# A token tower on one Trainium2 core: high/low splits for every expert unit, and a new SBUF layout

## The chip, the cores and the metric

The kernel runs on one core of a Trainium2 chip. The number that counts is the device time of one execution in microseconds (us). Five engines work side by side, each with its own program in order: TensorE (PE in the profile; its weight loads are PEld), VectorE (DVE), ScalarE (ACT), GpSimd (POOL) and SyncE (SP), which only issues DMAs here. They meet at semaphores.

## The reference

```python
h = jnp.take(w, x, axis=0)                                   # 16 x 128 tokens, width 128
h = h + attention(layernorm(h))                              # distance-softmax attention, head 64
x = layernorm(h)
leaf = leaf_probs(x)                                         # soft tree of depth 3: 8 experts
hid = gelu(einsum('nd,edh->neh', x, w1) + b1)                # 8 experts, 128 -> 512
y = einsum('neh,ehd->ned', hid, w2) + b2                     # 512 -> 128
h = h + einsum('ned,ne->nd', y, leaf)
```

The experts are by far the largest part: 2048 tokens times 8 experts times two matrix products.

## The kernel before

The tokens go in 4 groups of 512 (`g` or `n`, 0 to 3). In a group each expert is cut into two **units** (`u`, 0 to 15), each of 256 hidden channels. A unit is: `up` on TensorE (into the PSUM tile `hid[u % 2]`), GELU on ScalarE (into `g_full[u % 2]`), a split of the result into a high part `g_hi` and a low part `g_lo`, and `down` on TensorE (into `y[e % 2]`). The split lets products of float32 accuracy be made of three products in the cheaper type fp32r: high times high, high times low weight, and low times high. So `up` and `down` of a split unit are six matmuls of 512 columns each. The high part is a copy with rounding, on ScalarE (line 496) or on VectorE (line 670), by the table `hi_on_act`; the low part is always a subtraction on VectorE (line 672), with both inputs in SBUF. `down` starts when the high part is there and waits once more, behind its first four matmuls, for the low part (line 932).

Two units of each group but the last, 9 and 10, are handled in another way: `in_whole` keeps their GELU result unsplit in `g_whole`, and `down` multiplies it in plain float32 with the raw weights (line 925), two matmuls that the profile shows as four records. These units have no split.

The order is written out by hand as a loop over steps `s` of a group on each engine. On TensorE step `s` issues `up(s + 2)`, then a piece of the attention of the next group (transposed scores at 5, probabilities turned at 8, their product with the values at 9, `attend`), then `down(s)`. On VectorE step `s` issues the mixing of a finished expert into the sum (`mix`, line 682, at even steps), pieces of the next group's attention (at 8 the copy of the turned probabilities, line 618; at 9 `attend` and `moments`, lines 626 to 585; at 11 `normalize`, line 591), and `split(s + 2)`. In group 0 VectorE also rounds the weight tiles 12 to 15 (line 697, tiles 14 and 15 at step 7). GpSimd adds each mixed expert (line 376) and, in group 0 only, computes the low parts of the weight tiles (`weights_low`, line 369: tiles 14 and 15 at steps 8 and 9), the power that gives the inverse deviation (line 360) and the gathers of the group after next.

The engines' queues are in order. So a wait on VectorE holds whatever stands behind it, and a `down` that waits for its low part holds every later `up`.

Of the kernel before, what the change touches and what calls it, by code (L numbers as in the profile page):

```python
# [6 lines left out]
def bass_lm_tower_kernel(  # L7
# [22 lines left out]
    f32r = mybir.dt.float32r  # L30
    i32 = mybir.dt.int32
    ALU = mybir.AluOpType
    ACT = mybir.ActivationFunctionType
    AX = mybir.AxisListType

    P = 128
    NB, S = x.shape
    D = tok_w.shape[1]
    HD = wq.shape[0]
    E, _, HID = w1.shape  # L40
    NODES = rw.shape[0]
    GB = 4
    G = NB // GB
    N = GB * S
    KT = HID // P
    UT = 2
# [3 lines left out]
    VQ = HD + D  # L50
    LN_EPS = 1e-5
    LAM_MIN = 0.001
    ROWS = NODES + E + E * KT
    assert S == P and D == P and N * 4 == 2048 and UPE == 2 and 2 * HD == P

# [6 lines left out]
    with ctx:  # L62
        def sb(name, shape, dt=f32):
            return ctx.enter_context(nc.sbuf_tensor(name, shape, dt))
# [14 lines left out]
        lam = sb("lam", [P, 6])  # L79
        warm = sb("warm", [P, 1])  # L80
        neg_half = sb("neg_half", [P, GB])
        w1_raw = sb("w1_raw", [P, E, HID])
        w2_raw = sb("w2_raw", [P, E, KT, D])
        w1_hi = sb("w1_hi", [P, E, HID], f32r)
        w1_lo = sb("w1_lo", [P, E, HID], f32r)
        w2_hi = sb("w2_hi", [P, E, KT, D], f32r)
        w2_lo = sb("w2_lo", [P, E, KT, D], f32r)


        stats = [sb("stats_attn", [P, GB, 6]), sb("stats_ffn", [P, GB, 6])]  # L90
# [15 lines left out]
        rinv = sb("rinv", [P, GB])  # L106
        prob_t = sb("prob_t", [P, N])
        x_t = sb("x_t", [P, N])
        x_hi = sb("x_hi", [P, N], f32r)
        x_lo = sb("x_lo", [P, N], f32r)  # L110
        z = sb("z", [P, GB, NODES])
        th = sb("th", [P, GB, NODES])
        side = sb("side", [P, GB, NODES, 2])
        leaf2 = sb("leaf2", [P, GB, 2, 2])
        leaf3 = sb("leaf3", [P, 4, 2, GB])
        leaf_t = sb("leaf_t", [E * GB, S])
        leaf_bc = sb("leaf_bc", [P, E, N])
        g_full = sb("g_full", [P, 2, UT * N])
        g_hi = sb("g_hi", [P, HS, UT * N], f32r)
        g_lo = sb("g_lo", [P, HS, UT * N], f32r)  # L120
        g_whole = sb("g_whole", [P, 2, UT * N])
        acc = sb("acc", [P, N])
        part = sb("part", [P, 2, N])

        hid = [ctx.enter_context(nc.psum_tensor(f"hid{i}", [P, UT * N], f32)) for i in range(2)]
        y = [ctx.enter_context(nc.psum_tensor(f"y{i}", [P, N], f32)) for i in range(2)]
# [87 lines left out]
        def b1_t(e, k):  # L214
            c = NODES + E + e * KT + k
            return small_t[:, c:c + 1]
# [40 lines left out]

        def in_whole(g, u):  # L260
            return g < G - 1 and u in (9, 10)

        def hi_on_act(g, u):
            return u not in ((1, 6, 8, 15) if g < G - 1 else (1, 6, 9, 10, 15))

        SPLIT_UNITS = [(g, u) for g in range(G) for u in range(U) if not in_whole(g, u)]
        ACT_UNITS = [(g, u) for g, u in SPLIT_UNITS if hi_on_act(g, u)]
        DVE_UNITS = [(g, u) for g, u in SPLIT_UNITS if not hi_on_act(g, u)]

        def lows_up_to(i):  # L270

            return len([1 for g, u in SPLIT_UNITS if g * U + u <= i])

        def wait_high(engine, g, u):
            alike, done = (ACT_UNITS, g_hi_act) if hi_on_act(g, u) else (DVE_UNITS, g_hi_dve)
            engine.wait_ge(done, alike.index((g, u)) + 1)

        def whole_g(u):
            return g_whole[:, u % 2, :]


        DVE_TILES = 2
# [138 lines left out]
        def _(act):  # L421
# [57 lines left out]
            def gelu(g, u):  # L479
                e, kp, i = u // UPE, u % UPE, g * U + u  # L480
                for t in range(UT):
                    act.wait_ge(up_done, i * UT + t + 1)
                    if t == 0 and in_whole(g, u):
                        if g > 0:
                            act.wait_ge(down_done, i - U + 1)
                    elif t == 0 and i >= 2:
                        act.wait_ge(g_lo_done, lows_up_to(i - 2))
                    to = whole_g(u) if in_whole(g, u) else g_full[:, u % 2, :]
                    last = nc.scalar.activation(to[:, t * N:(t + 1) * N], hid[u % 2][:, t * N:(t + 1) * N], ACT.Gelu,  # L489
                                                bias=b1_t(e, kp * UT + t))  # L490
                last.then_inc(gelu_done, 1)
                if not in_whole(g, u) and hi_on_act(g, u):
                    act.wait_ge(gelu_done, i + 1)
                    if i >= HS:
                        act.wait_ge(down_done, i - HS + 1)
                    nc.scalar.activation(g_hi[:, u % HS, :], g_full[:, u % 2, :], ACT.Copy).then_inc(g_hi_act, 1)  # L496
# [63 lines left out]
        def _(dve):  # L560
# [99 lines left out]
                                  side[:, :, 3:7, :], ALU.mult).then_inc(leaf3_ready, 1)  # L660

            def split(g, u):
                if in_whole(g, u):
                    return
                i = g * U + u
                if not hi_on_act(g, u):
                    dve.wait_ge(gelu_done, i + 1)
                    if i >= HS:
                        dve.wait_ge(down_done, i - HS + 1)
                    dve.tensor_copy(g_hi[:, u % HS, :], g_full[:, u % 2, :]).then_inc(g_hi_dve, 1)  # L670
                wait_high(dve, g, u)
                dve.tensor_tensor(g_lo[:, u % HS, :], g_full[:, u % 2, :], g_hi[:, u % HS, :].bitcast(f32),  # L672
                                  ALU.subtract).then_inc(g_lo_done, 1)
# [70 lines left out]
            for g in range(G):  # L744
                n = g + 1
                for s in range(U):
                    c = whole(n) if n < G else None
                    if s == 0 and g > 0:
                        leaves(g)
                        mix(g - 1, E - 1)  # L750
                    if s == 2 and g > 0:
                        finish(g - 1)
                    if g == 0 and s == 2:
                        weights_high((12, 13))
                    if g == 0 and s == 7:
                        weights_high((14, 15))
                    if s == 3:
                        mix(g, 0)
                    if s % 2 == 0 and s > 2 and s != 10:
                        mix(g, s // 2 - 1)  # L760
                    if c:
                        if s == 1 and g > 0:
                            normalize(0, c)
                        if s == 4:
                            queries(c)
                        if s == 5:
                            query_norms(c)
                            shifts(c)
                        if s == 8:
                            probs_turned(c)  # L770
                        if s == 9:
                            attend(c)
                            moments(1, c)
                        if s == 11:
                            normalize(1, c)
                        if s == 13:
                            input_low(c)
                        if s == 15:
                            router_bias(n)
                    if n + 1 < G and s == 15:  # L780
                        moments(0, whole(n + 1))
                    if s + 2 < U:
                        split(g, s + 2)
                    elif c:
                        split(n, s + 2 - U)
                    if s == 9:
                        mix(g, 4)
                    if g == 0 and s == 0:
                        normalize(0, c)
# [19 lines left out]
        def _(pe):  # L809
# [101 lines left out]
            def down(g, u):  # L911
                e, kp, i = u // UPE, u % UPE, g * U + u
                dst = y[e % 2][:, :]
                if in_whole(g, u):
                    pe.wait_ge(gelu_done, i + 1)
                else:
                    wait_high(pe, g, u)
                if g == 0 and kp == 0:
                    weights_split(2 * e + 1)
                if kp == 0 and e != 1 and (g > 0 or e >= 2):  # L920
                    pe.wait_ge(mixed, g * E + e - 1)
                if in_whole(g, u):
                    for t in range(UT):
                        k = kp * UT + t
                        last = mm(dst, w2_raw[:, e, k, :], whole_g(u)[:, t * N:(t + 1) * N], start=k == 0, stop=k == KT - 1)  # L925
                    last.then_inc(down_done, 1)
                    return
                for t in range(UT):
                    k = kp * UT + t
                    mm(dst, w2_hi[:, e, k, :], g_hi[:, u % HS, t * N:(t + 1) * N], start=k == 0, stop=False)  # L930
                    mm(dst, w2_lo[:, e, k, :], g_hi[:, u % HS, t * N:(t + 1) * N], start=False, stop=False)  # L931
                pe.wait_ge(g_lo_done, lows_up_to(i))
                for t in range(UT):
                    k = kp * UT + t
                    last = mm(dst, w2_hi[:, e, k, :], g_lo[:, u % HS, t * N:(t + 1) * N], start=False, stop=k == KT - 1)  # L935
                last.then_inc(down_done, 1)
# [127 lines left out]
```

## Time and profile before

| | |
|---|---|
| median of 3 runs | 236.47 us (236.32 to 236.49) |
| the profiled execution's own time | 236.39 us |
| its span, first to last instruction | 234.6 us |
| mean granted clock of TensorE | 0.996 of full |
| PE busy | 219.6 us (94%) |
| DVE busy | 173.9 us (74%) |
| ACT busy | 170.0 us (72%) |
| POOL busy | 92.2 us (39%) |

The span is the profiled execution without 1.8 us around it. Group 0's experts begin at about 29 us; one group takes 52.8 us after that. Shares are means over stages: an engine at 74% can still be the late one in some steps.

### The profile page before, as it was taken

To read this page: it belongs to the slowest core of one execution; us is meant where nothing else is said; L and a number is where in the kernel's file an instruction comes from. 1 tells how busy PE (TensorE), PEld (TensorE's weight loads), DVE (VectorE), ACT (ScalarE), POOL (GpSimd) and SP (SyncE) were. 2 spreads that over 40 slices of the span, in tenths; PEclk is the share of its full clock that TensorE was granted. 3 is DMA by queue.
4 is the path that set the end of the run, shared out by engine and by line. 5 is a ranking of instruction groups with operands and counts; after the bars stand their busy time and mean duration, and the time that the engine had idled before them with its cause. 6 is when DMAs were issued, how large, how long until landed. Compare 5 with 4: busy or idle time off the path is not lost.

```text
span 234.6 us, 3012 instructions
## 1 busy us (share of the span) xinstructions
PE 219.6 (94%) x1020; PEld 173.5 (74%) x1020; DVE 173.9 (74%) x315; ACT 170.0 (72%) x255; POOL 92.2 (39%) x74
## 2 busy tenths in 40 slices
PE   0987899999999989999999989999999999999992
PEld 0765776788778867888778867888778888888881
DVE  2758689999796797666496797666497776888684
ACT  2278789779587778779587778779587788677850
POOL 4667508378688260213088260213052220222222
PEclk9999999999999999999999999999999999999998
DMA  2499009000001009200001009200000009200001
GB/s 44 128 296 341 29 27 334 1 3 0 0 0 34 14 3 302 101 4 1 0 1 34 14 3 298 104 3 0 0 0 0 4 13 329 64 0 3 0 0 45
DMA packets 11261, 15.11 MB, mean 64 GB/s; under 512 B 1311, under 2 KB 7918, under 8 KB 11246
## 3 DMA queue, kind: packets, MB, share of 16 engines
q1 hardware_dynamic: 10558, 13.87, 18.7%
q0 software_dynamic: 512, 1.05, 1.7%
q8 instruction: 8, 0.13, 0.2%
q14 instruction: 7, 0.06, 0.1%
q10 hardware_dynamic: 176, 0.01, 0.0%
HBM read 13.81 MB, written 1.11 MB: 64 GB/s over the span
## 4 chain that ended last, share of the span: by engine, by line
PE 76%; DVE 12%; ACT 5%; issue 2%; POOL 1%; SPq 1%; DMA 1%; ACTq 0%; POOLq 0%
PE hid L890 11%; PE hid L895 11%; PE hid L891 11%; PE y L930 10%; PE y L931 10%; PE y L935 10%; PE y L925 4%; DVE g_lo L672 4%; ACT g_full L489 2%; PE pa L848 1%; PE pa L839 1%; ACT g_hi L496 1%; DMA w_raw<-in_L_ffn_w_dram 1%; PE pa L863 1%; PE pa L823 1%
## 5 line engine op out<-in xcount | busy, mean ns | idle before, releaser
L489 ACT ACTIVATE g_full<-hid,small_t 128x512 f32<-128x512 f32 x116 | 78.7, 687 | 33.9 <-PE hid L895 32.3
L672 DVE TENSOR_TENSOR g_lo<-g_full,g_hi 128x1024 fp32r<-128x1024 f32 x58 | 81.3, 1404 | 23.4 <-ACT g_hi L496 22.8
L376 POOL TENSOR_TENSOR acc<-acc,part 128x512 f32<-128x512 f32 x27 | 38.1, 1412 | 98.2 <-DVE part L682 98.2
L890 PE MATMUL hid<-x_hi,w_hi 128*128 128x512 f32 (+1 forms) x132 | 54.9, 417 | 0.9 <-ACT x_hi L469 0.9
L891 PE MATMUL hid<-x_hi,w_lo 128*128 128x512 f32 (+1 forms) x132 | 50.9, 387 | 0.0
L895 PE MATMUL hid<-x_lo,w_hi 128*128 128x512 f32 (+1 forms) x132 | 50.9, 389 | 0.0
L930 PE MATMUL y<-g_hi,w_hi 128*128 128x512 f32 x116 | 47.2, 406 | 0.2 <-DVE acc L682 0.2
L931 PE MATMUL y<-g_hi,w_lo 128*128 128x512 f32 x116 | 45.9, 396 | 0.0
L496 ACT ACTIVATE g_hi<-g_full 128x1024 fp32r<-128x1024 f32 x41 | 43.4, 1060 | 1.3
L935 PE MATMUL y<-g_lo,w_hi 128*128 128x512 f32 x116 | 36.5, 396 | 0.0
L890 PEld LDWEIGHTS hid<-x_hi,w_hi 128*128 128x128 f32 x132 | 24.9, 189 | 7.5 <-issue 2.1
L891 PEld LDWEIGHTS hid<-x_hi,w_lo 128*128 128x128 f32 x132 | 24.9, 189 | 5.9 <-issue 1.4
L895 PEld LDWEIGHTS hid<-x_lo,w_hi 128*128 128x128 f32 x132 | 24.6, 188 | 5.3 <-DVE x_lo L637 0.2
L369 POOL TENSOR_TENSOR w_lo<-w_raw,w_hi 128x512 fp32r<-128x512 f32 x14 | 22.0, 1591 | 10.1 <-DVE xn L591 8.7
L935 PEld LDWEIGHTS y<-g_lo,w_hi 128*128 128x128 f32 x116 | 21.7, 188 | 5.5 <-DVE g_lo L672 0.4
L930 PEld LDWEIGHTS y<-g_hi,w_hi 128*128 128x128 f32 x116 | 21.9, 189 | 5.0 <-issue 0.6
L931 PEld LDWEIGHTS y<-g_hi,w_lo 128*128 128x128 f32 x116 | 21.9, 189 | 4.6
L682 DVE SCALAR_TENSOR_TENSOR part<-y,small_t,leaf_bc 128x512 f32<-128x512 f32 x27 | 20.1, 744 | 2.0 <-PE y L935 2.0
L353 POOL DMA_INDIRECT h<-in_L_tok_w_dram,ids_cols x16 | 19.0, 1189 | 6.0 <-issue 3.1
L670 DVE CAST g_hi<-g_full 128x1024 fp32r<-128x1024 f32 x17 | 14.5, 853 | 3.1 <-ACT g_full L489 2.7
L360 POOL TENSOR_TENSOR rstd_ffn<-veps_ffn,neg_half 128x4 f32<-128x4 f32 (+1 forms) x5 | 7.2, 1439 | 14.8 <-DVE veps_ffn L585 14.8
L925 PE MATMUL y<-g_whole,w_raw 128*128 128x512 f32 x24 | 11.3, 592 | 0.0
(120 smaller groups left out, 207.4 us busy)
## 6 DMA issues: line engine op xcount, KB each, us to landing
leaf_bc<-leaf_scratch SPq DMA_DIRECT2D x16, 512.0 KB, 5.5
w_raw<-in_L_ffn_w_dram SPq DMA_DIRECT2D x16, 256.0 KB, 6.0
out_dram<-h SPq DMA_DIRECT2D x3, 256.0 KB, 5.6
h<-in_L_tok_w_dram,ids_cols POOLq DMA_INDIRECT x16, 3.3
out_dram<-h SPq DMA_DIRECT2D x2, 128.0 KB, 1.8
wv_rows<-in_L_attn_Wv_dram SPq DMA_DIRECT2D x1, 64.0 KB
leaf_scratch<-leaf_t SPq DMA_DIRECT2D x4, 16.0 KB, 1.4
wkq_rows<-in_L_attn_Wk_dram SPq DMA_DIRECT2D x1, 32.0 KB
```

Source lines behind the costliest of these rows:

```text
L369: nc.gpsimd.tensor_tensor(lo_tile(t), raw_tile(t), hi_tile(t).bitcast(f32), ALU.subtract).then_inc(w_lo_pool, 1)
L376: nc.gpsimd.tensor_tensor(acc[:, :], acc[:, :], part[:, e % 2, :], ALU.add).then_inc(added, 1)
L489: last = nc.scalar.activation(to[:, t * N:(t + 1) * N], hid[u % 2][:, t * N:(t + 1) * N], ACT.Gelu, bias=b1_t(e, kp * UT + t))
L496: nc.scalar.activation(g_hi[:, u % HS, :], g_full[:, u % 2, :], ACT.Copy).then_inc(g_hi_act, 1)
L672: dve.tensor_tensor(g_lo[:, u % HS, :], g_full[:, u % 2, :], g_hi[:, u % HS, :].bitcast(f32), ALU.subtract).then_inc(g_lo_done, 1)
L890: mm(dst, w_hi, x_hi[:, toks], start=True, stop=False)
L891: mm(dst, w_lo, x_hi[:, toks], start=False, stop=False)
L895: return mm(dst, w_hi, x_lo[:, toks], start=False, stop=True)
L925: last = mm(dst, w2_raw[:, e, k, :], whole_g(u)[:, t * N:(t + 1) * N], start=k == 0, stop=k == KT - 1)
L930: mm(dst, w2_hi[:, e, k, :], g_hi[:, u % HS, t * N:(t + 1) * N], start=k == 0, stop=False)
L931: mm(dst, w2_lo[:, e, k, :], g_hi[:, u % HS, t * N:(t + 1) * N], start=False, stop=False)
L935: last = mm(dst, w2_hi[:, e, k, :], g_lo[:, u % HS, t * N:(t + 1) * N], start=False, stop=k == KT - 1)
```

## The change

Four things. No unit is left in plain float32: `in_whole`, `g_whole` and the branch of `down` for it go, and units 9 and 10 of groups 0 to 2 are split as the others are. The high part of units 8, 9 and 10 is made on VectorE in every group (before: unit 8 in groups 0 to 2, units 9 and 10 in the last group). On VectorE the split of unit 9 is moved from step 7 to step 8, behind the copy of the turned probabilities, in the groups that have a next one. And the tiles that TensorE reads are allocated behind the small ones, with a gap, so that they start at multiples of 2 KB within a partition (before: `w1_*` and `w2_*` 64 bytes past such a multiple, `x_hi` and `x_lo` 1664 bytes past, `g_hi` and `g_lo` 800 bytes past, counted from the partition's start); `leaf_bc` goes behind them.

```diff
+    GAP = 312
-        def in_whole(g, u):
-            return g < G - 1 and u in (9, 10)
-
-        def hi_on_act(g, u):
-            return u not in ((1, 6, 8, 15) if g < G - 1 else (1, 6, 9, 10, 15))
+        def hi_on_act(u):
+            return u not in (1, 6, 8, 9, 10, 15)
...
+        sb("gap_to_2k", [P, GAP])
+        w1_raw = sb("w1_raw", [P, E, HID])
...
+        x_hi = sb("x_hi", [P, N], f32r)
+        x_lo = sb("x_lo", [P, N], f32r)
         g_full = sb("g_full", [P, 2, UT * N])
         g_hi = sb("g_hi", [P, HS, UT * N], f32r)
         g_lo = sb("g_lo", [P, HS, UT * N], f32r)
-        g_whole = sb("g_whole", [P, 2, UT * N])
         acc = sb("acc", [P, N])
         part = sb("part", [P, 2, N])
+        leaf_bc = sb("leaf_bc", [P, E, N])
...
-                    if t == 0 and in_whole(g, u):
-                        if g > 0:
-                            act.wait_ge(down_done, i - U + 1)
-                    elif t == 0 and i >= 2:
-                        act.wait_ge(g_lo_done, lows_up_to(i - 2))
-                    to = whole_g(u) if in_whole(g, u) else g_full[:, u % 2, :]
+                    if t == 0 and i >= 2:
+                        act.wait_ge(g_lo_done, i - 1)
...
-                    if s + 2 < U:
+
+                    if c and s == 8:
+                        split(g, 9)
+                    if s + 2 < U and not (c and s == 7):
                         split(g, s + 2)
-                    elif c:
+                    elif c and s != 7:
                         split(n, s + 2 - U)
...
-                if in_whole(g, u):
-                    for t in range(UT):
-                        k = kp * UT + t
-                        last = mm(dst, w2_raw[:, e, k, :], whole_g(u)[:, t * N:(t + 1) * N], start=k == 0, stop=k == KT - 1)
-                    last.then_inc(down_done, 1)
-                    return
```

How the order changes on VectorE in group 0, from the split of unit 8 (the first CAST of `g_hi` below) to the split of unit 11. Before:

```order
L670 CAST g_hi<-g_full 128x1024
L672 TENSOR_TENSOR g_lo<-g_full,g_hi 128x1024
L697 CAST w1_hi<-w1_raw 128x512
L697 CAST w2_hi<-w2_raw 128x512
L682 SCALAR_TENSOR_TENSOR part<-y1,small_t,leaf_bc 128x512
L618 TENSOR_SCALAR prob_t<-pa0 128x512
L626 RECIPROCAL rinv<-pa0 128x2
L626 RECIPROCAL rinv<-pa1 128x2
L631 SCALAR_TENSOR_TENSOR h<-pa0,rinv,h 128x128 x2
```

Now (line 683 is the old 697, 668 the old 682, 606 the old 618, 656 and 658 the old 670 and 672, 614 the old 626):

```order
L656 CAST g_hi<-g_full 128x1024
L658 TENSOR_TENSOR g_lo<-g_full,g_hi 128x1024
L683 CAST w1_hi<-w1_raw 128x512
L683 CAST w2_hi<-w2_raw 128x512
L668 SCALAR_TENSOR_TENSOR part<-y1,small_t,leaf_bc 128x512
L606 TENSOR_SCALAR prob_t<-pa0 128x512
L656 CAST g_hi<-g_full 128x1024
L658 TENSOR_TENSOR g_lo<-g_full,g_hi 128x1024
L656 CAST g_hi<-g_full 128x1024
L658 TENSOR_TENSOR g_lo<-g_full,g_hi 128x1024
L614 RECIPROCAL rinv<-pa0 128x2
L614 RECIPROCAL rinv<-pa1 128x2
```

Four large instructions, the splits of units 9 and 10, now stand between the copy of the turned probabilities and `attend`. In groups 1 and 2 the same four stand there, without the two weight tiles ahead of them.

On TensorE `down` of units 9 and 10 was in groups 0 to 2:

```order
L925 MATMUL y<-g_whole,w_raw 128x512 x2
```

and is now, as for every other unit:

```order
L910 MATMUL y<-g_hi,w_hi 128x512
L911 MATMUL y<-g_hi,w_lo 128x512
L910 MATMUL y<-g_hi,w_hi 128x512
L911 MATMUL y<-g_hi,w_lo 128x512
L915 MATMUL y<-g_lo,w_hi 128x512 x2
```

with the wait for the high part ahead of the first and the wait for the low part ahead of the last two.

## Rows read from the trace of the kernel before

**Rows 1.** Page, section 4: shares of the chain that ended last, by engine.

```profile
PE 76%; DVE 12%; ACT 5%; issue 2%; POOL 1%; SPq 1%; DMA 1%; ACTq 0%; POOLq 0%
```

**Rows 2.** Chain, group 1: start us, us, what; `down(6)`'s first and last, float32 `down(9)`.

```profile
101.98 0.24 PE y L930
...
102.91 0.47 PE y L935 x2
...
114.43 1.72 PE y L925 x4
```

**Rows 3.** Timeline, DVE, group 0: start us, us, engine line op tiles shapes [idle before].

```profile
53.40 0.68 DVE L670 CAST g_hi<-g_full 128x1024 fp32r<-128x1024 f32 x1
54.11 2.19 DVE L672 TENSOR_TENSOR g_lo<-g_full,g_hi 128x1024 fp32r<-128x1024 f32 x1
56.23 2.96 DVE L697 CAST w_hi<-w_raw 128x512 fp32r<-128x512 f32 x2
59.11 0.74 DVE L682 SCALAR_TENSOR_TENSOR part<-y,small_t,leaf_bc 128x512 f32<-128x512 f32 x1
59.77 0.67 DVE L618 TENSOR_SCALAR prob_t<-pa 128x512 f32<-128x512 f32 x1
61.70 0.24 DVE L626 RECIPROCAL rinv<-pa 128x2 f32<-128x2 f32 x2 [1.25 <-PE pa L863]
...
64.45 0.17 DVE L585 TENSOR_SCALAR veps_ffn<-moment_ffn 128x4 f32<-128x4 f32 x1
64.53 1.22 DVE L672 TENSOR_TENSOR g_lo<-g_full,g_hi 128x1024 fp32r<-128x1024 f32 x1
...
68.90 1.10 DVE L591 TENSOR_SCALAR xn<-h,moment_ffn,rstd_ffn 128x128 f32<-128x128 f32 x4
```

**Rows 4.** Timeline, POOL, group 0, the weight rows one by one.

```profile
53.56 1.67 POOL L376 TENSOR_TENSOR acc<-acc,part 128x512 f32<-128x512 f32 x1 [2.03 <-DVE part L682]
55.19 2.29 POOL L369 TENSOR_TENSOR w_lo<-w_raw,w_hi 128x512 fp32r<-128x512 f32 x1
57.43 1.47 POOL L369 TENSOR_TENSOR w_lo<-w_raw,w_hi 128x512 fp32r<-128x512 f32 x1
59.92 1.28 POOL L376 TENSOR_TENSOR acc<-acc,part 128x512 f32<-128x512 f32 x1 [1.02 <-DVE part L682]
61.17 2.51 POOL L369 TENSOR_TENSOR w_lo<-w_raw,w_hi 128x512 fp32r<-128x512 f32 x2
64.70 1.92 POOL L360 TENSOR_TENSOR rstd_ffn<-veps_ffn,neg_half 128x4 f32<-128x4 f32 x1 [1.02 <-DVE veps_ffn L585]
```

**Rows 5.** Timeline, PE, group 0: `down(9)` and the turning of the normalized tokens.

```profile
61.49 1.88 PE L925 MATMUL y<-g_whole,w_raw 128*128 128x512 f32 x4
...
71.89 0.60 PE L823 MATMUL pa<-ident,xn 128*128 128x128 f32 x4
```

**Rows 6.** Timeline, ACT, groups 0 and 1: GELU of units 9 and 10.

```profile
56.77 2.42 ACT L489 ACTIVATE g_whole<-hid,small_t 128x512 f32<-128x512 f32 x4
...
109.61 2.42 ACT L489 ACTIVATE g_whole<-hid,small_t 128x512 f32<-128x512 f32 x4
```

**Rows 7.** Timeline, DVE and POOL, group 1, steps 8 and 9.

```profile
110.80 0.69 DVE L618 TENSOR_SCALAR prob_t<-pa 128x512 f32<-128x512 f32 x1 [1.06 <-PE pa L856]
114.47 0.24 DVE L626 RECIPROCAL rinv<-pa 128x2 f32<-128x2 f32 x2 [2.98 <-PE pa L863]
...
109.82 1.28 POOL L376 TENSOR_TENSOR acc<-acc,part 128x512 f32<-128x512 f32 x1 [3.63 <-DVE part L682]
```

**Rows 8.** Timeline, PE: half-width `up` matmuls, tokens' first half, then second half.

```profile
23.57 0.28 PE L890 MATMUL hid<-x_hi,w_hi 128*128 128x256 f32 x1
...
24.16 0.28 PE L891 MATMUL hid<-x_hi,w_lo 128*128 128x256 f32 x1
...
27.01 0.28 PE L891 MATMUL hid<-x_hi,w_lo 128*128 128x256 f32 x1
...
27.84 0.28 PE L895 MATMUL hid<-x_lo,w_hi 128*128 128x256 f32 x1
```

More of the change, by code:

```diff
@@ L81, in bass_lm_tower_kernel @@
         neg_half = sb("neg_half", [P, GB])
[L82 to L87, printed above, removed]
         stats = [sb("stats_attn", [P, GB, 6]), sb("stats_ffn", [P, GB, 6])]
@@ L108, in bass_lm_tower_kernel @@
         x_t = sb("x_t", [P, N])
-        x_hi = sb("x_hi", [P, N], f32r)
-        x_lo = sb("x_lo", [P, N], f32r)
         z = sb("z", [P, GB, NODES])
@@ L116, in bass_lm_tower_kernel @@
         leaf_t = sb("leaf_t", [E * GB, S])
-        leaf_bc = sb("leaf_bc", [P, E, N])
+        sb("gap_to_2k", [P, GAP])
+        w1_raw = sb("w1_raw", [P, E, HID])
+        w2_raw = sb("w2_raw", [P, E, KT, D])
+        w1_hi = sb("w1_hi", [P, E, HID], f32r)
+        w1_lo = sb("w1_lo", [P, E, HID], f32r)
+        w2_hi = sb("w2_hi", [P, E, KT, D], f32r)
+        w2_lo = sb("w2_lo", [P, E, KT, D], f32r)
+        x_hi = sb("x_hi", [P, N], f32r)
+        x_lo = sb("x_lo", [P, N], f32r)
         g_full = sb("g_full", [P, 2, UT * N])
@@ L256, in rows @@
             return h[:, g * GB:(g + 1) * GB, :]
-        def in_whole(g, u):
-            return g < G - 1 and u in (9, 10)
-        def hi_on_act(g, u):
-            return u not in ((1, 6, 8, 15) if g < G - 1 else (1, 6, 9, 10, 15))
[L266 to L272, printed above, removed]
+        def hi_on_act(u):
+            return u not in (1, 6, 8, 9, 10, 15)
+        UNITS = [(g, u) for g in range(G) for u in range(U)]
+        ACT_UNITS = [(g, u) for g, u in UNITS if hi_on_act(u)]
+        DVE_UNITS = [(g, u) for g, u in UNITS if not hi_on_act(u)]
         def wait_high(engine, g, u):
-            alike, done = (ACT_UNITS, g_hi_act) if hi_on_act(g, u) else (DVE_UNITS, g_hi_dve)
+            alike, done = (ACT_UNITS, g_hi_act) if hi_on_act(u) else (DVE_UNITS, g_hi_dve)
             engine.wait_ge(done, alike.index((g, u)) + 1)
-        def whole_g(u):
-            return g_whole[:, u % 2, :]
         DVE_TILES = 2
@@ L482, in gelu @@
                     act.wait_ge(up_done, i * UT + t + 1)
-                    if t == 0 and in_whole(g, u):
-                        if g > 0:
-                            act.wait_ge(down_done, i - U + 1)
-                    elif t == 0 and i >= 2:
-                        act.wait_ge(g_lo_done, lows_up_to(i - 2))
-                    to = whole_g(u) if in_whole(g, u) else g_full[:, u % 2, :]
-                    last = nc.scalar.activation(to[:, t * N:(t + 1) * N], hid[u % 2][:, t * N:(t + 1) * N], ACT.Gelu,
-                                                bias=b1_t(e, kp * UT + t))
+                    if t == 0 and i >= 2:
+                        act.wait_ge(g_lo_done, i - 1)
+                    last = nc.scalar.activation(g_full[:, u % 2, t * N:(t + 1) * N], hid[u % 2][:, t * N:(t + 1) * N],
+                                                ACT.Gelu, bias=b1_t(e, kp * UT + t))
                 last.then_inc(gelu_done, 1)
-                if not in_whole(g, u) and hi_on_act(g, u):
+                if hi_on_act(u):
                     act.wait_ge(gelu_done, i + 1)
@@ L662, in split @@
             def split(g, u):
-                if in_whole(g, u):
-                    return
                 i = g * U + u
-                if not hi_on_act(g, u):
+                if not hi_on_act(u):
                     dve.wait_ge(gelu_done, i + 1)
@@ L913, in down @@
                 dst = y[e % 2][:, :]
[L914 to L917, printed above, removed]
+                wait_high(pe, g, u)
                 if g == 0 and kp == 0:
@@ L921, in down @@
                     pe.wait_ge(mixed, g * E + e - 1)
-                if in_whole(g, u):
-                    for t in range(UT):
-                        k = kp * UT + t
-                        last = mm(dst, w2_raw[:, e, k, :], whole_g(u)[:, t * N:(t + 1) * N], start=k == 0, stop=k == KT - 1)
-                    last.then_inc(down_done, 1)
-                    return
                 for t in range(UT):
@@ L931, in down @@
                     mm(dst, w2_lo[:, e, k, :], g_hi[:, u % HS, t * N:(t + 1) * N], start=False, stop=False)
-                pe.wait_ge(g_lo_done, lows_up_to(i))
+                pe.wait_ge(g_lo_done, i + 1)
                 for t in range(UT):
```

## The prediction

> **What bounds the kernel now.** I read the shares of the chain first, then the chain itself, then the engines' timelines in steps 5 to 12 of groups 0 and 1. The chain lies on TensorE for 76% of the span, and what is left is mostly the start, where the experts have not begun [rows 1]. Inside a group TensorE runs matmul on matmul: a `down` of a split unit goes from 101.98 to 102.91 + 0.47 = 103.38, so 1.40 us for six fp32r matmuls, 0.233 each; a float32 `down` takes 1.72 [rows 2]. So a microsecond saved on TensorE comes out whole, as long as VectorE has each low part ready in time. The second thing to see is how VectorE and GpSimd block each other. In group 0 GpSimd's add ends at 53.56 + 1.67 = 55.23, and VectorE's subtraction, which stood from 54.11, ends 1.07 behind it, at 56.30, though alone it takes 1.22. GpSimd's weight row, standing since 55.19, ends 1.18 behind that, at 57.48; the next one at 58.90, and the second of VectorE's weight casts 0.29 behind it, at 59.19 [rows 3, 4]. Each engine waits for the whole of the other's instruction, and when both have work they take turns. The spot where this matters is group 0, steps 8 and 9: VectorE comes to `attend` at 61.70 having been idle only 1.25 us [rows 3], while in group 1 it was idle 2.98 us there [rows 7].
>
> **The change part by part.**
>
> *Float32 units gone.* Six `down` (units 9 and 10 of three groups) go from 1.72 to 1.40: 6 x 0.32 = 1.92 us less on TensorE [rows 2]. It is certain as work; whether it shows is a matter of the waits.
>
> *New splits.* Each of the six units needs a cast (0.68 alone [rows 3]) and a subtraction (1.22 [rows 3]) on VectorE: 6 x 1.90 = 11.4 us more on an engine that was idle a quarter of the time. What counts is where they stand: all four of a group between the copy of the turned probabilities and `attend`, 3.8 us where 2.98 or 1.25 us were idle.
>
> *Group 1 (and 2).* The copy ends at 110.80 + 0.69 = 111.49; GpSimd's add is over by 111.10 and it has nothing more to do there [rows 7]. Cast and subtraction of unit 9 end at 112.2 and 113.4, those of unit 10 at 114.1 and 115.3; ScalarE's four GELU instructions end at 112.03, in time [rows 6]. `down(9)` begins at 114.4 [rows 2] and finds its operands. `attend` begins at 115.3 instead of 114.47, 0.8 us late. Behind it to the variance lie 64.62 - 61.70 = 2.92 us [rows 3], then the subtraction for unit 11, 1.22: 119.4. TensorE first has `down(9)`, `up(12)`, `down(10)` and `up(13)`, four times 1.40, and the four high matmuls of `down(11)`, 0.93 (an `up` is six such matmuls too); it needs the low part at about 120.9. So 1.5 us are to spare, and the 0.64 us of each of these groups come out: 2 x 0.64 = 1.28 us less. If that cover were gone, the loss would be what `attend` is late, at most 0.8.
>
> *Group 0.* Here GpSimd adds from 59.92 to 61.20 and then has two weight rows of 2.51 together [rows 4]. VectorE's copy ends at 60.44; the cast of unit 9 has to stand until 61.20 and ends at about 61.8 (2 x 0.29 behind the add for double width, an estimate from the weight casts). Then by turns: weight row to 63.0, subtraction of unit 9 to 64.0, weight row to 65.2, cast of unit 10 to 65.8, its subtraction, alone now, to 67.0. `attend` to variance 2.92: 69.9. Unit 11's subtraction: 71.1. The small power on GpSimd stands behind it (before, it ended at 66.62, 0.87 behind the subtraction that ended at 65.75 [rows 3, 4]): 72.0. The mix ends at 71.8, unit 12's subtraction waits for the power and ends at 73.1, GpSimd's add takes its turn to 74.2, and `normalize` (1.10 for four, the first of them held) is done at about 75.1.
> TensorE meanwhile: `down(9)` starts at 61.8 (before 61.49 [rows 5]), does its four high matmuls to 62.7, stands until 64.0, ends at 64.5. Every `up` behind it is held, since the queue is in order. `up(12)` to 65.9, `down(10)` with 0.15 of waiting to 67.5, `up(13)` to 68.9, `down(11)` to 69.8, then a wait to 71.1, end 71.6; `up(14)` 73.0, `down(12)` 74.4, and the turning of the normalized tokens waits for 75.1. Before it started at 71.89 [rows 5]. So group 0 becomes 3.2 us longer, its own saving of 0.64 taken off already. From there VectorE has gaps again and TensorE leads.
> What is held on VectorE behind these casts is `attend`, and behind that the low parts of 11 and 12 and the inverse deviation; on GpSimd the add of expert 4 and the gathers of group 2 behind it, which VectorE needs at the group's end. I put nothing on those and take some tenths into the upper end.
>
> *Unit 8 of the last group* goes from ScalarE to VectorE: 0.68 [rows 3] in a stage with no attention work, hidden; at most one such cast if not.
>
> *The layout.* No row shows a tile at a multiple of 2 KB, so bounds. The nearest rows are the half-width `up` matmuls: the first half of the tokens lies across a 2 KB multiple (1664 to 2688), the second does not. Their starts are (24.16 - 23.57) / 5 = 0.118 and (27.84 - 27.01) / 7 = 0.119 us apart [rows 8]. That says zero, and I take zero. Far ends: the float32 rows stream 512 columns twice in 1.72 / 4 = 0.43, 0.215 a pass, so if all 756 fp32r matmuls ran so, 756 x 0.018 = 13.6 us less; and at the slowest step of 0.24 [rows 2], 756 x 0.007 = 5.3 more.
> The half-width rows speak for no effect of where an operand lies. The Trainium skill, page "SBUF — State Buffer", section "Who interferes with whom", has the same from the other side: only the port pair shared by VectorE and GpSimd causes contention, and TensorE never waits on anyone; by that the layout is worth nothing. Against it stands "TensorE: Matmul & The Clock Gate", section "Wait — 56ns, not 53.3ns?": a warm matmul of 512 columns starts 215.7 ns behind the last. The trace has 233 for fp32r, which is 17 ns more for each; should the layout give all of them back, the gain by that figure would be about 13 us.
>
> *Sum.* 236.39 (the profiled execution's own time) + 3.2 - 1.28 = 238.3. The median of the runs shown, 236.47, is 0.08 above it, under what I can resolve; I predict 238.3.
>
> **The rivals.**
>
> *B, VectorE is not overtaken (20%), faster.* If VectorE's casts and subtractions get the ports ahead of the waiting weight rows of GpSimd, the four end at 61.8, 63.0, 63.7 and 64.9; `attend` to variance 67.8, unit 11's subtraction 69.0. TensorE waits 0.3 for the cast and 0.3 for unit 9's subtraction, comes to `down(11)`'s low part at 68.6, waits 0.4, and turns the tokens at 72.4 instead of 71.9. Then 236.39 + 0.5 - 1.28 = 235.6; with every wait gone 234.5. It decides from the point where group 0 loses less than 1.28. For it: it is one or two turns that make the whole difference. Against it: the weight casts of VectorE did take turns one by one with the same GpSimd rows two microseconds earlier [rows 3, 4].
>
> *C, the layout speeds the fp32r matmuls (15%).* Against: rows 8. For: 0.233 against 0.215 a pass needs a cause [rows 2], and the tiles of `down` start at an odd multiple of 32 bytes (800). The whole way to the float32 rate would be 13.6 us; I take a tenth to a third of it, 1 to 5 us, on top of the forecast's waits: 233 to 237, in the middle 235.
>
> *D, the layout slows them (5%).* Half of 5.3 on top: 241.
>
> *E, in between (7%).* One of the turns goes the other way, and group 0 loses about what the others gain: 236.4.
>
> **How the numbers follow.** The forecast, with the turns as in the trace, has 53%; its own range is 237.3 to 239.3 (from the first two stalls of group 0 alone, about 2.2, to late gathers added). A measurement of this kernel tells some 0.2%, 0.47 us, from no change. Faster: B and most of C, 0.32. Same: E and a little of C, 0.09. Slower: forecast and D, 0.59. The range has to reach B's 235.6 and the middle of C; below 234.8 I leave about 0.12, above 239.5 about 0.07.
>
> **What would show it.** In the changed profile: the waits table has TensorE standing for line 658's `g_lo` (the subtraction), which is nearly absent from it now, for some 2.5 us over two or three waits, all between 61 and 72 us; the timeline of group 0 has the subtraction of unit 9 at over 2 us, with a weight row of GpSimd ended about 1.1 before it ends; the turning of the normalized tokens at 75; and in groups 1 and 2 the same step without such a wait, each of these groups 0.6 us shorter. Steps between starts of the six matmuls of a `down` of 0.233 as before would show the layout neutral; 0.23 or less would show it at work. Wrong is the forecast if `down(11)` in group 0 finds its low part, or if TensorE is the one waited for all along.

## The result, and the profile after

| | before | after |
|---|---|---|
| median, same chip (13 runs each) | 236.42 us (236.26 to 236.60) | 236.84 us (236.61 to 237.13) |
| the profiled execution's own time | 236.39 us | 236.73 us |
| span | 234.6 us | 234.9 us |

The ratio is 1.0019, with a 95% interval of 1.0011 to 1.0027. The changed kernel is 0.4 us slower. The forecast was 1.9 us slower: the direction is right, the size is not.

Behind the small difference stand larger ones that nearly cancel. The best place to see them is a mark that every group has on TensorE: the start of the turning of normalized tokens, `pa<-ident,xn`. Its first one before is at 71.89 [rows 5]; the others, from the timeline of TensorE (start us, us, engine line op tiles shapes), the kernel before:

```profile
89.97 0.60 PE L823 MATMUL pa<-ident,xn 128*128 128x128 f32 x4
124.67 0.60 PE L823 MATMUL pa<-ident,xn 128*128 128x128 f32 x4
177.46 0.60 PE L823 MATMUL pa<-ident,xn 128*128 128x128 f32 x4
```

and the kernel after:

```profile
74.71 0.66 PE L812 MATMUL pa<-ident,xn 128*128 128x128 f32 x4 [0.34 <-DVE xn L579]
93.53 0.60 PE L812 MATMUL pa<-ident,xn 128*128 128x128 f32 x4
127.15 0.60 PE L812 MATMUL pa<-ident,xn 128*128 128x128 f32 x4
178.78 0.60 PE L812 MATMUL pa<-ident,xn 128*128 128x128 f32 x4
```

The first is in group 0, step 12; the second in group 1, step 2; the third in group 1, step 12; the fourth in group 2, step 12. After minus before: +2.82, +3.56, +2.48, +1.32, and +0.3 at the end of the span. So group 0 loses 2.8 us, its end loses another 0.74, groups 1 and 2 win 1.1 each, and the rest wins 1.0, splits and layout together.

What TensorE waited for in the kernel after, between 60 and 90 us (engine line, what for: us, times, longest):

```profile
PE y L915 <- DVE g_lo L658: 1.9, 2, 1.0
PE pa L863 <- DVE leaf L646: 1.5, 1, 1.5
PE pa L812 <- DVE xn L579: 0.3, 1, 0.3
PE y L910 <- DVE g_hi L656: 0.2, 1, 0.2
```

In the kernel before, the same stretch has one row:

```profile
PE pa L874 <- DVE leaf L658: 0.7, 1, 0.7
```

And VectorE after, from the copy of the turned probabilities on:

```profile
59.73 0.67 DVE L606 TENSOR_SCALAR prob_t<-pa 128x512 f32<-128x512 f32 x1
60.33 1.39 DVE L656 CAST g_hi<-g_full 128x1024 fp32r<-128x1024 f32 x1
61.75 2.19 DVE L658 TENSOR_TENSOR g_lo<-g_full,g_hi 128x1024 fp32r<-128x1024 f32 x1
63.86 1.78 DVE L656 CAST g_hi<-g_full 128x1024 fp32r<-128x1024 f32 x1
65.67 1.22 DVE L658 TENSOR_TENSOR g_lo<-g_full,g_hi 128x1024 fp32r<-128x1024 f32 x1
```

GpSimd beside it:

```profile
59.88 1.28 POOL L368 TENSOR_TENSOR acc<-acc,part 128x512 f32<-128x512 f32 x1 [1.02 <-DVE part L668]
61.12 3.97 POOL L361 TENSOR_TENSOR w_lo<-w_raw,w_hi 128x512 fp32r<-128x512 f32 x2
```

Three of the four instructions of the new splits are held by GpSimd: a cast that takes 0.68 alone takes 1.39 and 1.78, a subtraction of 1.22 takes 2.19. The first cast ends 0.56 behind GpSimd's add (61.16), the second 0.55 behind its last weight row (65.09). The fourth instruction, the subtraction at 65.67, is free. GpSimd is held too: the two weight rows took 2.51 before [rows 4] and take 3.97 now.

### The profile page after: what moved, and what is told of

It is laid out like the page before. It is cut to its first block, busy times and chain, and to the rows that moved or that the text cites. A ratio compares the mean times of both kernels' runs of the same rounds, so it can differ in the third digit from the quotient of the medians.

```text
span 234.9 us, 3056 instructions
## 1 busy us (share of the span) xinstructions
PE 216.5 (92%) x1032; PEld 175.2 (75%) x1032; DVE 188.6 (80%) x328; ACT 168.2 (72%) x254; POOL 96.6 (41%) x74
## 4 chain that ended last, share of the span: by engine, by line
PE 63%; DVE 17%; POOL 6%; issue 6%; ACT 5%; DMA 2%; POOLq 0%; DVEq 0%; ACTq 0%
PE y L910 9%; PE y L911 9%; PE y L915 9%; PE hid L879 9%; PE hid L884 9%; PE hid L880 9%; DVE g_lo L658 6%; POOL w_lo L361 2%; ACT g_full L477 2%; DVE g_hi L656 2%; DVE w_hi L683 2%; POOL rstd_ffn L352 1%; POOL acc L368 1%; DMA h<-in_L_tok_w_dram,ids_cols 1%; ACT g_hi L484 1%
## 5 line engine op out<-in xcount | busy, mean ns | idle before, releaser
L477 ACT ACTIVATE g_full<-hid,small_t 128x512 f32<-128x512 f32 x128 | 85.2, 688 | 34.7 <-PE hid L884 23.7
L658 DVE TENSOR_TENSOR g_lo<-g_full,g_hi 128x1024 fp32r<-128x1024 f32 x64 | 88.1, 1378 | 18.1 <-ACT g_hi L484 17.3
L368 POOL TENSOR_TENSOR acc<-acc,part 128x512 f32<-128x512 f32 x27 | 41.5, 1536 | 90.3 <-DVE part L668 90.2
L879 PE MATMUL hid<-x_hi,w_hi 128*128 128x512 f32 (+1 forms) x132 | 52.4, 398 | 0.9 <-ACT x_hi L461 0.9
L910 PE MATMUL y<-g_hi,w_hi 128*128 128x512 f32 x128 | 51.6, 403 | 0.4 <-DVE acc L668 0.2
L911 PE MATMUL y<-g_hi,w_lo 128*128 128x512 f32 x128 | 50.0, 391 | 0.0
L915 PE MATMUL y<-g_lo,w_hi 128*128 128x512 f32 x128 | 39.9, 393 | 1.9 <-DVE g_lo L658 1.9
L910 PEld LDWEIGHTS y<-g_hi,w_hi 128*128 128x128 f32 x128 | 24.1, 188 | 5.5 <-issue 0.6
L656 DVE CAST g_hi<-g_full 128x1024 fp32r<-128x1024 f32 x24 | 21.1, 879 | 2.4 <-ACT g_full L477 2.4
L423 ACT ACTIVATE w_hi<-w_raw 128x512 fp32r<-128x512 f32 x12 | 7.1, 621 | 3.2 <-DMA w_raw<-in_L_ffn_w_dram 3.2
```

The source lines that it names most:

```text
L368: nc.gpsimd.tensor_tensor(acc[:, :], acc[:, :], part[:, e % 2, :], ALU.add).then_inc(added, 1)
L477: last = nc.scalar.activation(g_full[:, u % 2, t * N:(t + 1) * N], hid[u % 2][:, t * N:(t + 1) * N], ACT.Gelu, bias=b1_t(e, kp * UT + t))
L879: mm(dst, w_hi, x_hi[:, toks], start=True, stop=False)
```

## The experiments

The line numbers shift by a few from kernel to kernel; the tiles tell which instruction a row is. The diffs are shortened (`...` and brackets stand for what is left out). The kernel before took 236.40 to 236.54 us (medians) on the four chips used here, so times of different experiments can be compared to about 0.1 us.

**Parts of the change.** First the layout and the splits, each alone. The layout alone is the change's allocation on the kernel before (`g_whole` kept, behind `leaf_bc`):

```diff
+        sb("gap_to_2k", [P, GAP])          # GAP = 312
+        w1_raw, w2_raw, w1_hi, w1_lo, w2_hi, w2_lo, x_hi, x_lo, g_full, g_hi, g_lo, acc, part, leaf_bc, g_whole
```

> The kernel before with the new allocation alone (g_whole put behind leaf_bc); units 9 and 10 stay float32 in groups 0 to 2. Theory (the layout quickens the fp32r matmuls, and only them): starts inside a down or up of the last group step by 0.227 us instead of 0.2325, over 720 full-width fp32r matmuls about 3 us less: 233.4 us. Rival (the quicker step in the changed kernel comes from the units being alike, not from where tiles lie): the step stays 0.2325 and the time 236.4.

Measured: 234.73 us (234.43 to 236.13), ratio 0.9932 [0.9910, 0.9954]. The layout is no longer neutral; it wins 1.8 us, not the 3 I then expected. Its marks in the middle of groups 1 and 2:

```profile
124.11 0.60 PE L825 MATMUL pa<-ident,xn 128*128 128x128 f32 x4
176.49 0.60 PE L825 MATMUL pa<-ident,xn 128*128 128x128 f32 x4
```

They are −0.56 and −0.97 against before, and −2.0 at the end of the span (232.6): 0.4 us a group while the next group's attention runs beside it, 1.0 in the last group.

The splits alone are the changed kernel with the old allocation:

```diff
-        sb("gap_to_2k", [P, GAP])
+        (w*_raw, w*_hi, w*_lo, x_hi, x_lo, leaf_bc back where they were)
```

> The changed kernel with the old allocation: splits for all units, unit 8 to 10 high on VectorE. Theory (the waits of group 0, 3.9 us of which 0.3 are hidden by nothing, and the collision at the group's end cost what they cost in the changed kernel; the layout gave about 2.7): 239.4 us, step 0.2325. Rival (the layout is worth nothing, the splits alone are the whole change): 236.8.

Measured: 239.08 us (238.82 to 239.21), ratio 1.0101 [1.0084, 1.0118]. Its marks:

```profile
75.23 0.66 PE L811 MATMUL pa<-ident,xn 128*128 128x128 f32 x4 [0.28 <-DVE xn L578]
94.07 0.60 PE L811 MATMUL pa<-ident,xn 128*128 128x128 f32 x4
128.14 0.60 PE L811 MATMUL pa<-ident,xn 128*128 128x128 f32 x4
180.28 0.60 PE L811 MATMUL pa<-ident,xn 128*128 128x128 f32 x4
```

They are +3.34 (of which 0.46 was there before the first split: the first full-width `up` begins at 29.22 instead of 28.76), +4.10, +3.47, +2.82, and +2.8 at the end. So without the layout group 0 costs 2.9, its end 0.76, and groups 1 and 2 give 0.63 and 0.65. Without the layout the splits end 0.8 above my forecast; the layout takes off 239.08 − 236.84 = 2.2 (2.0 by the marks at the end of the span, 2.8 − 0.46 − 0.3).

**Group 0.** If the waits of group 0 eat the gain, then leaving its units 9 and 10 in float32 and splitting only those of groups 1 and 2, with the new layout, must keep it:

```diff
-            return g < G - 1 and u in (9, 10)
+            return g == 0 and u in (9, 10)
```

(with `hi_on_act` and the order of the splits as in the changed kernel for groups 1 and 2).

> The changed kernel with units 9 and 10 of group 0 in plain float32 again, groups 1 and 2 split, new layout. Theory (all the loss of the splits lies in group 0 where GpSimd's weight rows take turns with VectorE): no wait of TensorE for a low part, group 0 as long as with the layout alone, 0.64 us saved in each of groups 1 and 2: 232.1 us. Rival (groups 1 and 2 lose as well, or the collision at the end of group 0 stays): 233.4 or more.

Measured: 233.09 us (232.95 to 233.41), ratio 0.9853 [0.9837, 0.9870]. It loses nothing in group 0 and takes 3.7 us less than the changed kernel. That is 1.0 above my expectation: I had put the layout at 3 us there, and it gives 2.

Is it the work on VectorE or its place? The same splits, with the high parts of units 9 and 10 of group 0 on ScalarE:

```diff
-            return u not in (1, 6, 8, 9, 10, 15)
+            return u not in ((1, 6, 8, 15) if g == 0 else (1, 6, 8, 9, 10, 15))
```

> The changed kernel with the high parts of units 9 and 10 of group 0 on ScalarE. Theory (two casts fewer on VectorE, each held by a GpSimd row): VectorE's subtraction of unit 9 ends at about 62.3 and that of unit 10 at about 64.5, in time for both down; attend starts at 64.5 instead of 66.8; one wait of TensorE of about 0.6 at down(11) is left: 236.84 - 2.5 - 0.7 = 233.6 us. Rival (the subtractions are what is held, the casts cost nothing; or ScalarE becomes late with unit 11): 236 or more.

Measured: 234.36 us (234.27 to 235.92), ratio 0.9911 [0.9880, 0.9943]. TensorE's waits between 59 and 90 us:

```profile
PE pa L863 <- DVE leaf L646: 1.5, 1, 1.5
PE y L915 <- DVE g_lo L658: 0.5, 1, 0.5
```

Two casts less on VectorE leave 0.5 of the 1.9 us of waits for low parts; the mark of group 0 is at 72.73, 0.84 late instead of 2.82, and 0.45 of that was there before the first split, as the experts began at 29.21 instead of 28.76. The saving of 2.5 us is the one expected. The other 0.7 us of the expectation did not come: the row for `leaf` is unchanged, a second, separate cost.

Are the turns with GpSimd what makes it costly? Here GpSimd's weight rows are taken earlier, so that fewer stand beside the new splits:

```diff
-... 5: (11,), 6: (12,), 7: (13,), 8: (14,), 9: (15,)}
+... 5: (11, 12), 6: (13,), 7: (14,), 8: (15,)}
```

> The changed kernel with GpSimd's weight rows of group 0 one place earlier (tiles 11 and 12 at step 5, 13 at 6, 14 at 7, 15 at 8), so that one row less stands beside the splits of units 9 and 10. Theory (VectorE and GpSimd take turns for whole instructions, and each GpSimd row beside a split costs VectorE 1.2 us): the subtraction of unit 10 ends 0.9 us earlier, the wait of down(11) shrinks as much: 236.0 us. Rival (the four added instructions are what is late, whatever GpSimd does): 236.8, or slower as rows are now beside unit 7.

Measured: 236.08 us (235.88 to 236.47), ratio 0.9981 [0.9968, 0.9994]. VectorE's timeline:

```profile
60.29 1.75 DVE L656 CAST g_hi<-g_full 128x1024 fp32r<-128x1024 f32 x1
62.07 2.19 DVE L658 TENSOR_TENSOR g_lo<-g_full,g_hi 128x1024 fp32r<-128x1024 f32 x1
64.18 0.68 DVE L656 CAST g_hi<-g_full 128x1024 fp32r<-128x1024 f32 x1
64.90 1.23 DVE L658 TENSOR_TENSOR g_lo<-g_full,g_hi 128x1024 fp32r<-128x1024 f32 x1
```

One turn is gone: the second cast is back at 0.68, 1.10 less. The first is 0.36 longer (1.75 instead of 1.39), since GpSimd's add ahead of it now ends at 61.48 instead of 61.16. The mark is at 73.94, 0.77 earlier than in the changed kernel, and the whole kernel is 0.76 faster than it.

**The end of group 0.** The 0.74 us between the first and the second mark I had put at nothing. The changed kernel there, VectorE and then GpSimd:

```profile
78.61 1.68 DVE L656 CAST g_hi<-g_full 128x1024 fp32r<-128x1024 f32 x1
...
81.47 0.74 DVE L668 SCALAR_TENSOR_TENSOR part<-y,small_t,leaf_bc 128x512 f32<-128x512 f32 x1
82.72 1.96 DVE L658 TENSOR_TENSOR g_lo<-g_full,g_hi 128x1024 fp32r<-128x1024 f32 x1 [0.50 <-ACT g_hi L484]
...
73.96 1.07 POOL L345 DMA_INDIRECT h<-in_L_tok_w_dram,ids_cols  x1 [0.17 <-POOL acc L368]
...
76.92 1.49 POOL L345 DMA_INDIRECT h<-in_L_tok_w_dram,ids_cols  x1 [0.31 <-issue]
78.44 1.30 POOL L368 TENSOR_TENSOR acc<-acc,part 128x512 f32<-128x512 f32 x1
...
82.30 1.29 POOL L368 TENSOR_TENSOR acc<-acc,part 128x512 f32<-128x512 f32 x1 [1.17 <-DVE part L668]
```

GpSimd's queue has three gathers in a row and the add behind them, as before the change, but now it is late: the add stands at 78.44 instead of 73.25. That add holds the cast of 78.61 (1.68 instead of 0.68); so `part` comes late, the next add at 82.30 holds the subtraction of 82.72 (1.96), and the leaf probabilities behind it keep TensorE 1.5 us instead of 0.7. The test moves group 0's third gather from step 11 to step 12, behind the add of that step:

```diff
+                    if g == 0 and s in (11, 12):
+                        for b in ((), (2, 3))[s - 11]:
+                            gather((n + 1) * GB + b, gathered_group[n])
-                    if n + 1 < G and s in gathers:
+                    elif n + 1 < G and s in gathers:
```

> The changed kernel with one gather of group 0 on GpSimd moved from ahead of the add of expert 5 to behind it. Theory (the add of expert 5, late behind three gathers, holds VectorE's cast of unit 15, the mix of expert 6 and its add come late, and that add holds unit 0's subtraction in group 1 on the path): the cast of unit 15 is free (0.7 us), the add of expert 6 is over before unit 0's subtraction, the step of 0.7 between the ends of down(15) of group 0 and down(1) of group 1 goes: 236.1 us. Rival (TensorE's wait at the leaves' transpose comes from the gathers landing late): 236.8, or slower, as the gathers of tiles 2 and 3 then end later.

Measured: 236.04 us (235.81 to 237.32), ratio 0.9989 [0.9978, 1.0000], 0.8 us under the changed kernel. VectorE, then TensorE's waits of this stretch:

```profile
78.53 0.68 DVE L659 CAST g_hi<-g_full 128x1024 fp32r<-128x1024 f32 x1
...
82.62 1.23 DVE L661 TENSOR_TENSOR g_lo<-g_full,g_hi 128x1024 fp32r<-128x1024 f32 x1 [1.49 <-ACT g_hi L487]
...
PE pa L866 <- DVE leaf L649: 0.7, 1, 0.7
```

Cast and subtraction have their free lengths, the wait for `leaf` is back at 0.7 and the second mark is as late as the first (+2.72 after +2.74). So the 0.8 us came from this queue.

**What of the layout works.** In the changed kernel the weights and every streamed tile (`x_hi`, `x_lo`, `g_hi`, `g_lo`) begin 0 bytes past a multiple of 2 KB in their partition. Before, the weights were at 64, `x` at 1664 and `g` at 800. The next kernels are the one with group 0 in float32, with other gaps. A `down` of the last group, from the chain (start us, us, what), before and then in that kernel:

```profile
205.91 0.23 PE y L930
...
207.31 0.23 PE hid L890
```

```profile
205.99 0.23 PE y L934
...
207.35 0.23 PE hid L894
```

From the first row of the `down` to the first of the `up` behind it: 1.40 against 1.36 us for six matmuls. First all tiles together 32 bytes off, then 64 bytes off (`GAP = 320`, `GAP = 328`), which takes the multiple of 2 KB away and leaves the distances between the tiles:

> The kernel of e3_group0_float32 with every tile of the block 32 bytes past a multiple of 2 KB. If multiples of 64 bytes are what counts: step 0.2325 in the last group or more, 235.9 us. If multiples of 32 bytes do, and the old layout was slow by the distance of weights to streamed tiles: 0.227, 233.1 us.

> The kernel of e3_group0_float32 with every tile of the block 64 bytes past a multiple of 2 KB. If 64-byte multiples are enough: 0.227, 233.1 us. If the multiple of 2 KB is needed (an operand of 2 KB then crosses no such boundary): 0.23 or more, over 234.5 us.

Measured: 233.10 us (232.93 to 233.27), ratio 0.9861 [0.9841, 0.9881], and 233.48 (232.81 and 234.15; in the profiled execution, the slower one, the experts began 1.3 us late), ratio 0.9877 [0.9844, 0.9910]. Mean step in the last group, between the starts of neighbouring matmuls of one `up` or `down`: 227 ns in both. No tile has to stand at a multiple of 2 KB.

Then the weights 64 bytes past it and the streamed tiles at it:

```diff
-    GAP = 312
+    GAP = 328
+        sb("gap_to_x", [P, 496])           # ahead of x_hi
```

> The kernel of e3_group0_float32 with the weight tiles 64 bytes past a multiple of 2 KB (as in the kernel before) and the streamed tiles x_hi, x_lo, g_hi, g_lo at multiples. Theory M (where the streamed operand lies decides): step in the last group stays 0.227 us, 233.1 us. Theory W (the weights decide): 0.2325, 235.9 us.

Measured: 235.89 us (235.69 to 236.12), ratio 0.9974 [0.9963, 0.9984]: 2.8 us more than at distance zero. The chain:

```profile
205.51 0.23 PE y L935
...
206.91 0.23 PE hid L895
```

1.40 again. So the distance between a streamed tile and the weights counts, not the place of either. Two more distances at once, to find which:

```diff
+        sb("gap_to_x", [P, 8])             # x at 32, then g at 128
+        sb("gap_to_g", [P, 24])
```

> The kernel of e3_group0_float32 with the weight tiles at multiples of 2 KB, x_hi and x_lo 32 bytes past one, g_hi and g_lo 128 bytes past one: two distances between weights and streamed tile in one look. Theory (what costs is a weight read and a stream whose addresses differ by an odd multiple of 32 or of 64 bytes): in the last group the up matmuls (x) step by about 0.233 us, the down matmuls (g) by 0.227. Rival (any distance that is no multiple of 2 KB costs): both by 0.233.

```diff
+        sb("gap_to_x", [P, 64])            # x at 256, then g at 64
+        sb("gap_to_g", [P, 464])
```

> As e9_x32_g128, with x_hi and x_lo 256 bytes past a multiple of 2 KB and g_hi and g_lo 64 bytes past one. Theory: up by 0.227, down by 0.233. Rival (multiples of 2 KB are what counts): both by 0.233.

One run each, 235.63 and 234.56 us (before, on that chip, 236.43). Mean steps in the last group, counted the same way; the granted clock of this stretch is 1.00 of full in every one of them:

| distance from the weights: `x`, `g` (bytes) | the same modulo 512 | `up` | `down` |
|---|---|---|---|
| 1600, 736 (before) | 64, 224 | 230 ns | 233 ns |
| 0, 0 (also with all tiles 32 or 64 off) | 0, 0 | 227 | 227 |
| 1984, 1984 | 448, 448 | 233 | 233 |
| 32, 128 | 32, 128 | 233 | 231 |
| 256, 64 | 256, 64 | 232 | 231 |

Both of my theories for these two runs fell in part: neither is 128 harmless, nor is 256. Among the distances between tiles only 0 was free. But TensorE reads the weights in slices of 512 bytes, and with the tiles at distance 0 the slices lie 0, 512, 1024 and 1536 bytes (modulo 2 KB) from the streamed tile. A `down` of an even unit uses the first two of these, one of an odd unit the last two. Behind the `down` of 205.99 above comes that of the other kind, in the same chain:

```profile
208.71 0.23 PE y L934
...
210.07 0.23 PE hid L894
```

It takes 1.36 too, and over the last group both kinds have a mean step of 227 ns. So 512, 1024 and 1536 are as free as 0, and 256 is not: in these runs what counts is the distance modulo 512 bytes.

**A better version.** Group 0 has room for one split if its high part comes from ScalarE: unit 9 split, unit 10 in float32, the rest as in the kernel with group 0 in float32:

```diff
-            return g == 0 and u in (9, 10)
+            return g == 0 and u == 10
```

> The kernel of e3_group0_float32 with unit 9 of group 0 split too (high part on ScalarE, low part behind the turned probabilities), unit 10 of group 0 in plain float32. Theory (VectorE bears one subtraction more there: attend at 62.3 instead of 61.7, no wait of TensorE for a low part): 0.32 us less than e3, 232.8 us. Rival (even one more instruction tips the steps behind it, or the add of expert 6 at the group's end runs into unit 0's split): 233.1 or more.

Measured: 232.72 us (232.52 to 233.94), ratio 0.9850 [0.9827, 0.9873]. TensorE's only wait in the stretch is the one for `leaf` that was always there, 0.7 us. Its first mark is at 71.67, 0.24 before that of the kernel with both in float32, and 0.30 when counted from the start of the experts (29.00 and 28.94). A float32 `down` costs 0.36 more in this layout (1.72 against 1.36). The times do not tell the two kernels apart: the medians are 0.37 apart, on two chips, and the ratios to the kernel before are 0.9850 and 0.9853.

## Why the prediction missed, step by step

*Group 0: right.* My walk had cast and subtraction of unit 9 end at 61.8 and 64.0, those of unit 10 at 65.8 and 67.0; the profile has 61.72, 63.94, 65.64 and 66.89. The low part of unit 11 ended at 70.85 (71.1), and the turning began at 74.71 (75.1). TensorE's own timeline, after:

```profile
61.77 0.50 PE L910 MATMUL y<-g_hi,w_hi 128*128 128x512 f32 x1 [0.15 <-DVE g_hi L656]
...
62.58 0.40 PE L911 MATMUL y<-g_hi,w_lo 128*128 128x512 f32 x1
63.99 0.73 PE L915 MATMUL y<-g_lo,w_hi 128*128 128x512 f32 x2 [1.01 <-DVE g_lo L658]
...
69.58 0.39 PE L911 MATMUL y<-g_hi,w_lo 128*128 128x512 f32 x1
70.90 0.73 PE L915 MATMUL y<-g_lo,w_hi 128*128 128x512 f32 x2 [0.94 <-DVE g_lo L658]
...
73.75 0.61 PE L915 MATMUL y<-g_lo,w_hi 128*128 128x512 f32 x2
```

The fourth high matmul of `down(9)` begins at 62.58; the next start was due at 62.81 and came at 63.99, 1.2 late; for `down(11)` 69.81 and 70.90, 1.1 late (1.3 foreseen for each). And a pair (the last two matmuls of a `down`, one row) that had to wait takes 0.73 instead of 0.61, so each stop costs 0.1 more to start again. With the layout's 0.2 taken off the marks, group 0 lost 3.0 where I had 3.2. Rival B, in which VectorE is not overtaken, is out: both casts of the new splits and the subtraction of unit 9 were held. The Trainium skill, page "SBUF — State Buffer", section "Who interferes with whom", which lets only the port pair of VectorE and GpSimd contend, agrees with these rows.

*Groups 1 and 2: right.* The splits gave 0.63 and 0.65 us (0.64 each), and no wait for a low part appears there.

*Unit 8 of the last group: right.* From the fourth mark to the end of the span lie 56.1 us in the changed kernel as with the layout alone.

*The layout: this step failed.* I took 0; it was worth 2.0 to 2.2 us here (alone 1.8 by the medians, 2.0 by the marks). The sign that the prediction named for it is there: steps of 0.227 in the last group, where it took 0.233. The reason for my 0 was [rows 8]: half-width `up` matmuls whose operand lies across a multiple of 2 KB and such that don't, 0.118 and 0.119 a step. Those rows could not show the effect, for two reasons. First, the two halves lie 1024 bytes apart and so at the same distance to the weights modulo 512 (64 bytes in both): the comparison varied the position and held the distance fixed. Second, half-width steps do not answer to the distance at all. The rows of the changed kernel that answer to [rows 8]:

```profile
23.60 0.28 PE L879 MATMUL hid<-x_hi,w_hi 128*128 128x256 f32 x1
...
24.19 0.28 PE L880 MATMUL hid<-x_hi,w_lo 128*128 128x256 f32 x1
...
27.04 0.28 PE L880 MATMUL hid<-x_hi,w_lo 128*128 128x256 f32 x1
...
27.87 0.28 PE L884 MATMUL hid<-x_lo,w_hi 128*128 128x256 f32 x1
```

(24.19 − 23.60) / 5 = 0.118 and (27.87 − 27.04) / 7 = 0.119, at distance zero as before it. Rows of another shape were taken as a bound for the full-width ones. The same section of the Trainium skill says that TensorE never waits on anyone. That led the same way, and the full-width steps go against it where one reads it as "the place of an operand costs nothing": moving the weights alone by 64 bytes costs 2.8 us of 233.1. The Trainium skill, page "TensorE: Matmul & The Clock Gate", section "Wait — 56ns, not 53.3ns?", puts the start-to-start time of 512 columns at 215.7 ns once warm; the best mean fp32r step in these runs is 227, at a granted clock of 1.00 of full, so of the 13 us estimated from that figure about 2 came.

*The end of group 0: this step was mis-sized.* I wrote "I put nothing on those", with some tenths into the upper end; it cost 0.8, as the last experiment on it shows. The prediction named the add and the gathers, and did not follow them to the next place where GpSimd and VectorE meet.

*The sum.* 236.39 + 3.0 + 0.75 − 1.28 − 2.1 = 236.8. So the two missed steps go opposite ways, and the larger one, the layout, decides. That the kernel still came out slower, as forecast, is close to luck: of the 1.9 us forecast, 0.4 were left. Rival C was its mechanism, with 1 to 5 us and a chance of 15%; what happened is the forecast's waits together with the lower part of C. Rival E named nearly the measured time, 236.4, but by another mechanism: it had one turn in group 0 go the other way, and none did.

What stays open: why the distance costs at all. Open too is why the new layout gives 0.4 us in each of groups 0 to 2 and 1.0 in the last. The steps show where it lies: with the new layout alone the mean is 228.8 ns in groups 1 and 2 and 227.2 in the last, while before the change it is 230 for `up` and 233 for `down` in both stretches.

## What to carry to other kernels

When two engines take turns, as VectorE and GpSimd do here, write down the turns instruction by instruction: here that gave the ends of four instructions to 0.2 us. Then carry the delay on to the next meetings of the two, as the late add did its damage 18 us behind the first new split. And before a row puts an effect at zero, ask whether it has the shape of the work in question and varies the quantity in question; with 750 matmuls, 3 to 5 ns a step are as much as all the waits of a group. For fp32r matmuls of 512 columns, try the streamed tiles and the weights at the same place modulo 512 bytes.

## What the hardware showed that I had not expected

An fp32r matmul of 512 columns takes 227 ns from one to the next in the last group where the weights and the streamed tile start at the same place modulo 512 bytes, and 230 to 233 at distances of 32, 64, 128, 256, 736, 1600 and 1984 bytes. Shifting all of them together by 32 or 64 bytes changes nothing (227).

The full-width effect has no counterpart at half width, where the step is 0.118 to 0.119 us in both layouts.

The walk let VectorE's subtraction for unit 12 wait for GpSimd's small power (69.80 to 71.72). It did not wait:

```profile
71.43 1.21 DVE L658 TENSOR_TENSOR g_lo<-g_full,g_hi 128x1024 fp32r<-128x1024 f32 x1
```

GpSimd's add came behind that subtraction and held `xn`, 2.09 instead of the 1.10 of [rows 3], as in the walk. The normalized tokens were ready 0.4 us before the end of the walk; 0.25 of that was there already at the low part of unit 11.
